# Cross-attention maxima from the queries' upper halves, two heads in the two row halves of TensorE's array

## The diff under test

The matmuls of a maxima item now contract 64 rows each in place of 128. The first takes a head of the unit's first two from rows 0 to 63 of `q_hl` with rows 0 to 63 of the keys, the second a head of the last two from rows 64 to 127 of `q_odd` with the keys' copy in rows 64 to 127. So an item holds heads 0 and 2, or 1 and 3, in place of 0 and 1, or 2 and 3, and VectorE writes the maxima at that stride. The lower halves of the queries no longer enter the maxima. The first item of a unit waits for ScalarE to have written the upper halves (`q_high`), no longer for VectorE to have written the lower ones. The score matmuls are as they were.

```diff
                         if k == 0:
-                            released(pe, ("query", i, 0))
+                            pe.wait_ge(sem("q_high"), i + 1)
...
-                        for s in range(2):
-                            h = 2 * heads + s
-                            last = mm(out[0:T, s, 0:hi - lo], q_hl[i % 2][:, h * T:(h + 1) * T], keyT_hi[j][:, lo:hi])
+                        for s, q in enumerate((q_hl, q_odd)):
+                            rows = slice(s * LAT, (s + 1) * LAT)
+                            last = mm(out[0:T, s, 0:hi - lo], q[i % 2][rows, heads * T:(heads + 1) * T], keyT_hi[j][rows, lo:hi])
...
-                        V.tensor_reduce(pmax[:, 2 * heads:2 * heads + 2, piece:piece + 1],
+                        V.tensor_reduce(pmax[:, heads:UH:UH // 2, piece:piece + 1],
```

## The program it belongs to

```python
q_r = jnp.einsum('bshq,hqr->bhsr', q_big, W_qr)
k_r = jnp.einsum('bld,hdr->bhlr', kv_rope, W_kr)
scores = jnp.einsum('bhsr,bhlr->bhsl', q_r, k_r)
attn = jax.nn.softmax(scores, axis=-1)
ctx_c = jnp.einsum('bhsl,bld->bhsd', attn, kv_rope)
```

## Where the time went without the edit

| | |
|---|---|
| measured time | 534.37 us, median of 3 (534.32 to 534.5) |
| profiled execution | 534.32 us, span 532.5 us on the slowest core |
| TensorE matmul busy | 492.4 us, 92% of the span |
| VectorE busy | 331.7 us, 62% |
| GpSimd busy | 269.7 us, 51% |
| ScalarE busy | 228.2 us, 43% |
| mean of one reduction of the maxima on VectorE | 1156 ns, 96 of them |
| share of TensorE in the chain that ended last | 75% |

### One profiled run, no edit

The page is one execution under the profiler, slowest core; times in us unless marked ns, Lnnn a source line. Parts: engine busy times, 40 slices in busy tenths (PEclk is TensorE's granted clock), DMA queues, the critical chain, the costliest instruction groups (busy, mean ns, idle before and its releaser), DMA issues.

```text
span 532.5 us, 10193 instructions; the slowest of 8 cores (529.3 to 532.5 us)
## 1 busy us (share of the span) xinstructions
PE 492.4 (92%) x3902; PEld 360.1 (68%) x3902; DVE 331.7 (62%) x623; ACT 228.2 (43%) x630; POOL 269.7 (51%) x268
## 2 busy tenths in 40 slices
PE   3999899898999999889999999999999999999895
PEld 2966568686777677755666668766668756665694
DVE  1386857468456667876667766587755687573232
ACT  1623443124545556414565533455444355455111
POOL 9055501125293320014889975359853398678201
PEclk9999999999999999999999999999999999999899
DMA  7960000002212222800000000000000000000000
GB/s 200 287 164 1 2 1 1 0 2 70 70 37 70 70 71 71 269 5 1 0 7 11 1 1 1 6 18 2 2 0 1 11 14 1 1 1 1 2 1 17
DMA packets 13755, 19.85 MB, mean 37 GB/s; under 512 B 2523, under 2 KB 9976, under 8 KB 13578
## 3 DMA queue, kind: packets, MB, share of 16 engines
q1 hardware_dynamic: 13706, 19.18, 12.7%
HBM read 18.20 MB, written 0.41 MB: 35 GB/s over the span
## 4 chain that ended last, share of the span: by engine, by line
PE 75%; DVE 11%; ACT 8%; issue 3%; DMA 1%; POOL 1%; SPq 0%; ACTq 0%; POOLq 0%; DVEq 0%
PE psum L612 71%; PE psum L701 2%; ACT prob_ring L984 2%; ACT probsT L984 2%; DMA a_bo<-in_L_attn_bo 1%; DVE pmax L1409 1%; DVE xf_tok L1203 1%; PE psum L650 1%; PE psum L815 1%; DVE stat L1195 1%; ACT hid L984 1%; DVE kblock L1364 1%; DVE drec L1419 1%; ACT q_hl L984 0%; PE psum L791 0%
## 5 line engine op out<-in xcount | busy, mean ns | idle before, releaser
L984 ACT ACTIVATE prob_ring<-psum 120x400 f32<-120x400 f32 (+2 forms) x224 | 101.2, 467 | 149.5 <-PE psum L612 147.1
L1558 POOL TENSOR_TENSOR scores<-scores,prob_ring 120x800 f32<-120x800 f32 x63 | 119.3, 1894 | 25.4 <-ACT prob_ring L984 19.9
L1409 DVE TENSOR_REDUCE pmax<-psum 100x2 f32<-100x960 f32 (+1 forms) x96 | 107.7, 1156 | 33.5 <-PE psum L612 33.4
L612 PE MATMUL psum<-prob_ring,ctx_tok 120*64 120x200 f32 (+1 forms) x768 | 75.6, 339 | 0.0
L612 PE MATMUL psum<-q_hl,hid 128*120 128x400 f16 (+1 forms) x192 | 67.8, 353 | 3.8 <-ACT prob_ring L984 1.3
L612 PEld LDWEIGHTS psum<-prob_ring,ctx_tok 120*64 120x64 f32 (+1 forms) x768 | 50.9, 136 | 21.8 <-issue 9.7
L612 PE MATMUL psum<-hid,q_hl 128*100 128x480 f16 (+1 forms) x192 | 54.9, 367 | 3.7 <-DVE q_hl L1401 2.3
L612 PEld LDWEIGHTS psum<-q_hl,hid 128*120 128x120 f16 (+1 forms) x192 | 25.2, 132 | 37.7 <-ACT prob_ring L984 19.1
L612 PE MATMUL psum<-q_hm,kblock 65*121 65x400 f16 (+1 forms) x144 | 48.0, 334 | 0.0
L1558 POOL TENSOR_TENSOR scores<-prob_ring 121x800 f32<-121x800 f32 x16 | 30.1, 1883 | 32.8 <-ACT prob_ring L984 32.5
L1481 POOL TENSOR_TENSOR kblock<-expq,rows_sb 128x400 f16<-128x400 f16 x32 | 26.5, 852 | 35.8 <-PE psum L612 26.2
(11 more groups left out here) (188 smaller groups left out, 900.1 us busy)
## 6 DMA issues: line engine op xcount, KB each, us to landing
prob_ring<-in_head_w SPq DMA_DIRECT2D x16, 288.0 KB, 2.8
f_W<-in_L_ffn_W SPq DMA_DIRECT2D x2, 1024.0 KB, 11.6
prob_ring<-in_head_w SPq DMA_DIRECT2D x16, 96.0 KB, 2.8
ctx_tok<-in_ctx SPq DMA_DIRECT2D x4, 360.0 KB
a_weights<-in_a_weights SPq DMA_DIRECT2D x1, 1024.0 KB
prob_ring<-in_head_w SPq DMA_DIRECT2D x16, 64.0 KB, 3.0
f_W<-in_L_ffn_w_gate SPq DMA_DIRECT2D x1, 1024.0 KB, 6.9
a_weights<-in_L_ffn_w_up SPq DMA_DIRECT2D x1, 1024.0 KB, 9.2
```

The source lines that it names most:

```text
L612: return nc.tensor.matmul(out, lhsT, rhs, start=start, stop=stop)
L984: return nc.scalar.activation(out, in_, func, **kw)
L1409: V.tensor_reduce(pmax[:, 2 * heads:2 * heads + 2, piece:piece + 1], w[0:T, :, 0:chunk_at((piece + 1) * CPIECE) - chunk_at(piece * CPIECE) ...
L1558: G.tensor_tensor(psums[0:K, :, :], old[0:K, :, :], prob[g % 4][0:K, :, :], ALU.add)\
```

## Measured

Faster: a run takes 0.53% less time than it did.

| | before | changed |
|---|---|---|
| median, runs taken with the prediction's result | 534.43 us (534.32 to 534.89, 4 runs) | 531.86 us (531.22 to 532.57, 4 runs) |
| ratio, 95% interval | | 0.9947 (0.9934 to 0.996) |
| span of the slowest core | 532.5 us | 530.2 us |

The account below looks back on a forecast made before the run. The prediction took TensorE to bound the stretch; about 3 us from pairs ahead of the values and about a third of 6 us from the other pairs made about 5 us of gain, giving 529.5 us, range 520 to 536 us.

Parts of the forecast that it names:

- TensorE bounds the stretch: From 410 to 470 us TensorE is busy 58.32 of 60 us, so maxima pairs lie almost wholly on the path.
- the two heads could stream at once: In each maxima pair, upper and lower array rows stream together, taking 0.205 us in place of 0.41 us.
- a lone item would hardly gain: A maxima pair between unsplit score matmuls pays at both ends: 0.205 + 0.09 + 0.11 = 0.405 us, against 0.41.
- the 19.7 us: What 96 maxima pairs would free on TensorE if each streamed in half the time, before any price for the split.
- case for a slower kernel: Each change between whole and split array empties it fully; 64 lone pairs take 0.13 us more each, 541 us; slower 0.19.
- The 3 us for the items ahead of the value products: A third of the pairs stand right ahead of the values, which already pay one edge: 32 x 0.1 us gained.
- The 2 us for a split of rows cheaper than one of columns: At half the price, the other 64 pairs give 0.1 us each, 6 us, of which about a third counts.
- the first maxima of a unit no longer waiting for VectorE's subtractions: At each unit's first maxima, dropping this wait frees up to 2.3 us, mostly taken up by other work.

Follow-up runs that it names:

- the copy alone: The changed kernel plus only ScalarE's further, unread copy of 64 x 200 in each unit and small clears by VectorE; 540.85 us, 1.0118 of the kernel before.

## Looking back

### Why the prediction was right, and where its reasons were not

The main cause of the gain is the dropped wait, not the two heads at once. With the wait for VectorE put back and the split into row halves kept, the kernel took 1.0003 of the time before (0.9984 to 1.0022), where the changed kernel takes 0.9947 (0.9934 to 0.996). On cores at full clock the part of the program from the first queries of this attention on takes 300.2 us before, 299.8 us with the split alone, and 298.4 us with both. The 1.4 us between the last two arise at three items, and nowhere else.

An item is two maxima matmuls of 480 or 484 columns, and a lone item is one between two score matmuls of full rows.

- Forecast: 529.5 us, 520 to 536; measured: 531.86 us. The direction and the range held. The sum had 5 us of gain, the measurement 2.6.
- That TensorE bounds the stretch was right. With all maxima in one half of the rows, an item took 0.20 us more on TensorE than in the changed kernel, 96 x 0.20 = 19 us in all, and 16.8 us of them came out at the end (315.2 for 298.4 us).
- That the two heads could stream at once was right: their starts are at most 0.01 us apart. The Trainium skill, "TensorE: Matmul & The Clock Gate", section "Part 3: Packing small matmuls — row/col tiling", has about 4 ns between such starts, and the trace, which is read to 0.01 us, agrees.
- That a lone item would hardly gain was nearly right, but the term was put at nothing and is a loss. The prediction took 0.09 us ahead and 0.11 us behind, 0.20 us, from the column split of the value products and sums. Measured is 0.26 us: 0.09 ahead, 0.13 within the item, and 0.04 on the matmul behind it. Against 0.20 us saved by overlap, a lone item takes 0.81 us with its neighbour for 0.75 us, and the 60 of them cost 3.2 us. That is where the 19.7 us went that halved streaming alone would have given: the items have a different form of the array than their neighbours, and pay for going there and back. They pay the same 0.26 us with both matmuls in one half of the rows, where nothing overlaps. The Trainium skill, "TensorEngine Tiling (Array Packing)", section "Key Properties", says that a change of tiling mode drains the engine. The trace agrees that a change costs; it costs less than the 0.33 us that the prediction's case for a slower kernel took for emptying it fully twice. Whether draining is what costs, the runs don't show: at each change the weight load, 0.12 to 0.13 us, also starts only with its matmul, where between full matmuls it started 0.16 to 0.21 us ahead.
- The 3 us for the items ahead of the value products came out. They are 30, not 32; they gain 0.07 to 0.12 us each, three of them 0.24, and 3.1 us together. But with the loss of the lone ones the split is worth nothing item by item, and 0.4 us in the time; those 0.4 us are not traced.
- The 2 us for a split of rows cheaper than one of columns was a wrong step: it was not cheaper, and the term is nothing.
- The step that failed most is the one on the first maxima of a unit no longer waiting for VectorE's subtractions: "up to 2.3 us", "mostly taken up by other work". One wait, of 1.08 us at the first unit's first item, is indeed worth nothing. VectorE still has the lower halves and three normalisations to do before its first reduction, and from the first write of `q_odd` to the reduction that closes the unit's maxima it is 9.34 us before (229.13 to 238.47) and 9.35 us after (229.81 to 239.16). The other three, 1.2 us, lie on TensorE where nothing else stood ready, and they brought 1.4 us. The trace of before had them apart; the prediction took the group's sum alone.
- The case for a slower kernel, 0.13 us more for each lone item and 541 us, had the right sign for those items at twice their size.

In brief, the sum of 5 us was 3 us for shared edges and 2 us for a cheaper split. The first was there, but the lone items took it back, and the second was not. The gain came mostly from the wait, to which the sum gave almost nothing, so that the forecast lay near the time partly by luck.

### What to carry to other kernels

Narrow matmuls that run two at once pay for going into the other form of the array and back: 0.26 us between full matmuls, a little more than the 0.20 us that two of 480 columns save. Ahead of the value products, which change the form anyway, the same items gained 0.07 us or more. So such pairs want to stand beside others of a split form, or together; several together wasn't run here. When a change also moves a wait, price it wait by wait, where each one stands. An aid added for an experiment, even a 0.33 us copy on an engine busy 43% of the time, can sit on the path in every unit, so run it alone too.

### What the runs showed of the hardware

Matmuls over 65 rows beside those over 128 cost no change of form: the q_hm matmul (65 rows) holds TensorE 0.17 us between full matmuls, while the item with 64 rows pays at both edges, even with all its matmuls in one half.

The clock fell at a new place. The granted clock (PEclk) of core 3 and then core 4 of the changed kernel in the opening, where the first unit's maxima wait on VectorE:

```profile
core 3: us, PE busy (x) PEld busy (x) DVE busy (x) ACT busy (x) POOL busy (x), PEclk, DMA share, GB/s
...
234.00:241.00 7.00, 7.00 (x31) 3.25 (x32) 5.62 (x6) 0.00 (x0) 0.00 (x0) 0.53 0.00 0
```

```profile
234.00:241.00 7.00, 6.23 (x48) 4.03 (x49) 5.29 (x6) 0.68 (x2) 0.00 (x0) 1.00 0.00 0
```

From 234 to 238 us core 3 is at 0.50, that is 1.2 instead of 2.4 GHz. Its late part is 530.2 - 229.9 = 300.3 us, 1.9 us longer than core 4's. This befell four of the eight cores in that execution and none in the kernel before, which had its own fall: three of eight cores, behind a wait of 1.6 us for VectorE at the end of the last unit (core 7):

```profile
497.00:501.00 4.00, 3.76 (x11) 2.69 (x12) 0.10 (x1) 0.00 (x0) 0.00 (x0) 0.63 0.00 0
```

What decides on the new fall is open. In the 4 us from its first write of `q_odd` TensorE was busy 2.35 us on core 3 and 2.40 us on core 4, which kept its clock; on cores of the kernel before it was 2.54 to 2.63 us. But with all maxima in one half of the rows it was busier, 2.77 to 2.81 us on two cores, and seven of eight cores fell there. With full rows, the early start and the further copy it was 2.35 us on core 7, and none fell. Over the profiled executions the fall goes with the items of 64 rows: four cores in the changed kernel, one with the wait put back, seven with one half of the rows, all eight with the copy alone, and none in the two kernels with full rows. These are single executions, so this is a hint and no more. Since the time is that of the slowest core, and the slowest in both kernels is one that fell, the clock took about as much from either (1.8 us before and 1.9 us after, each against core 4 of the same execution).
